# Reordering TensorE's work inside an attention step: router product behind the keys, values one slot later, patches split 3, 6, 6, 3, 4, 2

**Profile.** One profiled execution on the slowest core, in us unless ns is written; L12 is line 12 of the kernel. 1 busy time (PEld: TensorE's weight loads), 2 busy tenths in 40 slices (PEclk: granted clock), 3 DMA queues, 4 the chain that ended last, 5 costly groups with the idle time before them and its releaser, 6 DMA issues. The chain is left out here.

```text
span 2555.2 us, 51802 instructions
## 1 busy us (share of the span) xinstructions
PE 1942.7 (76%) x16288; PEld 1608.1 (63%) x16289; DVE 1719.6 (67%) x4446; ACT 1047.1 (41%) x1657; POOL 1185.5 (46%) x2040
## 2 busy tenths in 40 slices
PE   2788988888889889888889889887529999992000
PEld 2677777777667677677767767775328888882000
DVE  2467767766667677677767667775338889984555
ACT  0134444443444344344434434444226666662222
POOL 1012444444344344344434434444628888884444
PEclk9899999999999999999999999996559999996555
DMA  4445555555555455555545545543156555554675
GB/s 138 135 123 137 149 150 141 153 136 151 137 148 145 134 141 154 140 143 146 144 128 156 147 129 154 142 112 91 54 171 193 188 179 190 186 182 174 262 274 213
DMA packets 198740, 394.24 MB, mean 154 GB/s; under 512 B 45264, under 2 KB 139088, under 8 KB 187856
## 3 DMA queue, kind: packets, MB, share of 16 engines
q1 hardware_dynamic: 161616, 333.93, 44.9%
q0 software_dynamic: 36864, 57.15, 7.4%
HBM read 250.10 MB, written 139.82 MB: 153 GB/s over the span
## 5 line engine op out<-in xcount | busy, mean ns | idle before, releaser
L647 PE MATMUL ps_tok<-w_tok,xk 128*98 128x192 f32 x3072 | 593.3, 338 | 78.0 <-DMA k_aug<-key_rows 44.7
L988 DVE TENSOR_REDUCE maxes<-ps_m 114x4 f32<-114x912 f32 x384 | 422.3, 1100 | 321.8 <-PE ps_m L698 321.5
L647 PEld LDWEIGHTS ps_tok<-w_tok,xk 128*98 128x98 f32 x3072 | 484.6, 168 | 124.0 <-issue 81.7
L547 ACT ACTIVATE probs<-ps_e 114x912 f32<-114x912 f32 x384 | 355.9, 927 | 363.9 <-PE ps_e L722 329.1
L471 POOL DMA_INDIRECT xs_d<-x2p,slot x256 | 293.5, 1147 | 72.4 <-issue 72.4
L1303 POOL DMA_INDIRECT o_d<-o_g,dest x256 | 262.6, 1026 | 71.2 <-issue 55.4
L698 PE MATMUL ps_m<-k_aug,q_aug 49*114 49x228 f32 x1536 | 154.1, 279 | 82.3 <-DMA k_aug<-aug_d 80.9
L400 POOL TENSOR_TENSOR var_eps<-mv,eps 114x2 f32<-114x2 f32 x64 | 12.5, 195 | 407.4 <-DVE mv L1029 407.4
L742 PE MATMUL ps_oy<-probs,v 114*32 114x228 f32 x3072 | 198.2, 378 | 1.2 <-DVE o_n L1007 0.6
L722 PE MATMUL ps_e<-q_aug,k_aug 50*114 50x228 f32 x1536 | 185.0, 320 | 17.8 <-issue 16.2
L722 PEld LDWEIGHTS ps_e<-q_aug,k_aug 50*114 50x114 f32 x1536 | 109.0, 179 | 101.8 <-issue 78.5
(11 more groups left out here) (237 smaller groups left out, 5047.1 us busy)
## 6 DMA issues: line engine op xcount, KB each, us to landing
xk<-in_x_k SPq DMA_DIRECT2D x64, 1176.0 KB, 5.4
aug_d<-qk_c SPq DMA_DIRECT2D x256, 171.0 KB, 3.3
xg<-xs_d SPq DMA_DIRECT2D x64, 544.0 KB
q_aug<-aug_d SPq DMA_DIRECT2D x128, 171.0 KB, 4.2
k_aug<-aug_d SPq DMA_DIRECT2D x128, 171.0 KB, 4.2
parts<-o_d SPq DMA_DIRECT2D x19, 1152.0 KB, 6.6
wd<-in_down_k SPq DMA_DIRECT2D x64, 257.0 KB
q_aug<-aug_d SPq DMA_DIRECT2D x128, 85.5 KB, 3.3
```

The costliest lines, as they stand in the source:

```text
L547: nc.scalar.activation(probs[:, t, pp:pp + 2].rearrange("p a e n -> p e a n"), pair_scores(ps_e), ACT.Exp, scale=SCALE).then_inc(s["exp_do ...
L647: mm = pe.matmul(ps_tok[0:PT, t * E:(t + 1) * E], xk[b][:, k, t * PT:(t + 1) * PT], w_tok[:, k, :], start=(k == 0), stop=(k == KC + KH - 1))
L988: nc.vector.tensor_reduce(maxes[im.par][:, t, :, pp:pp + 2], pair_scores(ps_m), AX.X, ALU.max).then_inc(s["max_read"], 1)
```

**Timings so far.**

| what | value |
|---|---|
| median of 3 runs | 2561.42 us (2558.0 to 2569.46) |
| profiled execution, its time | 2557.03 us |
| its span | 2555.2 us, granted TensorE clock 0.907 |
| TensorE matmuls busy | 1942.7 us (76%) |
| VectorE busy | 1719.6 us (67%) |
| ScalarE busy | 1047.1 us (41%) |
| GpSimd busy | 1185.5 us (46%) |
| patch products, 3072 matmuls | 593.3 us |

**Reference program.**

```python
h = tok(x)                        # 64 images: 196 patches each, 5 shifted copies, 3840 -> 192, layernorm
h = concat([h, txt], axis=1)      # 196 + 32 = 228 tokens of 192
h = h + attn(layernorm(h))        # 12 heads of 16; softmax; out @ Wproj.T
h = h + ffn(layernorm(h))         # router gelu(x @ w1 + b1) @ w2 + b2, top 2 of 8 experts, 192 -> 256 -> 192

# attention
attn = einsum('bnhd,bmhd->bhnm', q, k) * SCALE
attn[..., 1:, 0] = -inf
out = einsum('bhnm,bmhd->bnhd', softmax(attn), v).reshape(b, n, c) @ Wproj.T
```

**Change tried.** On TensorE, in slot one, `router_hidden` comes directly behind `queries_keys(at[2], 1)`, and the first three patches move to the end of the slot, behind `attend(at[5], 2)`. `values(at[2])` moves from the end of slot three to slot four, behind that slot's scores. The 24 patches are split 3, 6, 6, 3, 4, 2 over the slots instead of 3, 6, 4, 4, 4, 3. On ScalarE, `weights(at[4], 3)` comes ahead of `read_values(at[2])`.

```diff
--- before.py
+++ after.py
@@ -597,10 +597,11 @@
                     weights(at[4], 2)
                 if at[6].live:
                     high_x2(at[6])
+                if at[4].live:
+                    weights(at[4], 3)
                 if at[2].live:
                     read_values(at[2])
                 if at[4].live:
-                    weights(at[4], 3)
                     read_attended(at[4], 0)
                 if at[5].live:
                     high_output(at[5])
@@ -825,11 +826,11 @@
                 scores(at[3], 2, 0)
                 if at[2].live:
                     queries_keys(at[2], 1)
-                patches(0, 3)
+                if at[7].live and at[7].par == 1:
+                    router_hidden(at[7], at[2])
                 if at[5].live:
                     attend(at[5], 2)
-                if at[7].live and at[7].par == 1:
-                    router_hidden(at[7], at[2])
+                patches(0, 3)
 
                 scores(at[3], 3, 1)
                 patches(3, 9)
@@ -843,14 +844,14 @@
                     turn_x2(at[6], at[2])
 
                 scores(at[3], 4, 2)
-                patches(9, 13)
+                patches(9, 15)
+
+                scores(at[3], 5, 3)
                 if at[2].live:
                     values(at[2])
-
-                scores(at[3], 5, 3)
                 if at[4].live:
                     attend(at[4], 0)
-                patches(13, 17)
+                patches(15, 18)
                 if at[5].live:
                     turn_output(at[5], at[2], at[6])
 
@@ -859,14 +860,14 @@
                 scores(at[2], 0, 4)
                 if at[1].live:
                     turn_tokens(at[1])
-                patches(17, 21)
+                patches(18, 22)
                 if at[5].live:
                     project_output(at[5], at[4])
 
                 scores(at[2], 1, 5)
                 if at[1].live:
                     queries_keys(at[1], 0)
-                patches(21, 24)
+                patches(22, 24)
                 if at[4].live:
                     attend(at[4], 1)
```

**Effect.** Change in run time: +1.6%.

The changed kernel takes 2601.93 us (median of 4 runs, 2586.03 to 2611.75) against 2559.71 us before (2551.61 to 2569.46). The ratio is 1.0157, 95% interval 1.0094 to 1.0221: slower by over 0.5%, where 2547 us was forecast.

A forecast was written before the change was run, and what follows sets the result against it. The prediction took the closed loop through the keys' load, 24.62 us a step, to bound the attention stage. Gains left over of 11 and 3 us gave 2561.4 - 14 = 2547 us, range 2528 to 2566.

The forecast's parts named there:

- The waits for the attended output and the biased patches vanish: TensorE, attention stage: the mean 1.06 us wait should nearly vanish, and most of the 1.03 us one be covered.
- The wait for the router's hidden layer was to stay: TensorE, attention stage: this wait stays, because ScalarE's GELU follows its exponential of the next slot.
- What is removed returns as a wait for the keys: Attention stage: most of the about 90 us removed returns, since the stretch ends on the keys' load.
- The longer wait is free: Attention stage: the loop closes in 24.62 us without the removed waits, so a longer keys' wait adds no time.
- the loop's three legs: Keys to residual, on to low parts, then through memory to the next keys: 3.34 + 8.61 + 12.67 = 24.62 us.
- The gains left over: Attention stage: 11 us from 10 to 12 steps with keys already there, perhaps 3 us from an earlier load start.
- stores of h1 and x2 that delay the keys' load: Stores start over 1 us earlier; keys' load 0.3 us later in each of 64 steps gives 2580 us; slower 0.09.

**Why the prediction was wrong.**

The prediction had four steps.

**The waits for the attended output and the biased patches vanish: right.** In 1400 us of the attention stage they fell from 54.1 and 28.9 us to 0.5 and 6.3 us. The wait for the router's hidden layer was to stay and did, 21.3 and 18.6 us.

**What is removed returns as a wait for the keys: right.** The step is a closed loop: the keys arrive from device memory, TensorE does the maxima, four patches and the output product, VectorE adds the residual and works on to the low parts of the next queries and keys (what their rounded copies leave over), these go out to memory and come back as the next keys. Neither removed wait lies where it sets that loop. The wait for the keys grew from 50.5 to 123.4 us, 73 us for the 76 us removed.

**The longer wait is free: wrong, and this is the step that failed.** The prediction took the loop's three legs as constants: 3.34 us from the keys to the residual, 8.61 us from there to the low parts, 12.67 us from these to the next keys. That step of 24.62 us was a short one, the mean was 27.00 us, but the second and third legs did keep their lengths: the second took 8.42 us on average before and 8.45 us after, the third 13.31 and 13.37 us, in router steps 16.70 and 16.49 us. The first did not. Behind an idle stretch of some 2.5 us the granted clock fell from 1.0 to 0.5 (2.4 to 1.2 GHz) in most steps, and the eight patch matmuls that follow took 2.40 us instead of 1.47 us. The leg from the keys to the residual took 4.63 us on average instead of 3.54 us. The clock fell in it in 36 of 51 steps instead of 4 of 53; in these 36 it took 5.17 us, in the other 15 it took 3.34 us. On average the leg grew by 1.1 us, and the whole step by 1.05 us. This is the main cause of the slowdown from 2559.7 to 2601.9 us. As a rough cross-check, an estimate: the granted clock from 250 to 1700 us went from 0.98 to 0.94; 0.04 less is 8% more of the time at half clock, 116 us, which costs at most half of that, 58 us, against 1.05 us in some 52 steps, 55 us, which is what the traced executions differ by.

The Trainium skill, TensorE: Matmul & The Clock Gate, section "Part 1: The HAM clock gate", says that the slow clock is the default and that activity releases it, and its section "HAM oscillation" describes a kernel in which each wait for a DMA sends the next burst off at the slow clock. The windows here agree in 36 of 51 steps: 1.00 up to the wait at 1033.92 us, 0.52 behind it; in the other 15 the clock stayed up.

Two experiments test this. With the old wait for the attended output put back into the changed kernel and no work moved, the ratio to the kernel before was 1.0029 (0.9999 to 1.0059) instead of 1.0157. A kernel with one more wait was faster; its idle time was split, the wait for the keys fell from 123.4 to 75.6 us, and the clock fell in the leg in 22 of 52 steps instead of 36 of 51. With four patches moved ahead of the keys, everything else as changed, it took 2475.8 us against 2566.9 us of the kernel before: the patches fill part of the wait and are gone from the leg, which took 2.39 us. This shows that the leg sets the step.

**The gains left over: not seen.** About 11 us were expected from steps in which the keys were already there, and 3 us from an earlier start of the next image's load. Before, the keys were already there in 5 of 53 steps; in the changed kernel TensorE waited for them in all 51, and no gain of either kind shows in the mean step, which grew. The way from the low parts to the keys was shorter by 0.21 us at best, in router steps (16.49 instead of 16.70 us).

The prediction gave a slower kernel a chance of 0.09 and named as the strongest way to it stores of h1 and x2 that delay the keys' load. That was not what happened: the time from the low parts to the keys did not grow. The possibility was named, the cause was not.

Two things stay open. Each half of the change alone costs about as much as the whole (ratio 1.0109 for the new order of router, attended product and first patches, 1.0143 for the later values with the new split and ScalarE's order, 1.0157 for both); why the halves overlap was not settled beyond the growth of the wait for the keys in both, by 36 and 39 us. And it is not known what decides whether the clock falls: with ten unread matmuls in the wait the longest wait for the keys was 1.5 us, and yet the clock fell in the leg in 15 of 51 steps; four of them cut the wait from 123.4 to 74.2 us, and left the clock at 0.95 and the ratio at 1.0116.

**What to carry to other kernels.**

Where a loop across several engines sets the step, waits removed outside that loop come back as a longer wait on it. On TensorE that need not be neutral: here several short waits were cheaper than one long one, because the clock fell more often behind the long one, and what followed that wait lay on the loop. So find the loop first, across memory if need be, then put work that the loop does not need into its wait, and take it off the leg behind it: here hiding 76 us of waits elsewhere cost 1.6%, and four patches moved on top of that by a few lines brought the kernel to 3.5% below the one before.

**What the hardware showed that was not expected.**

- The clock falls on waits that look harmless: in the changed kernel it fell behind 28 of the 30 waits for the keys of 2.5 us and more, behind 4 of 11 from 2 to 2.5 us and 4 of 8 from 1 to 2 us; in the kernel before, behind 3 of 26 from 1 to 2 us. The wait just ahead of it is thus not all that counts.
- Clock and time go together within one kernel too: the kernel before took 2564.0 us in a run at a mean granted clock of 0.908 and 2592.35 us in one at 0.899.
- Small matmuls can cost more than their columns say: ten fp32 products of 56 columns took 2.44 us at a granted clock of 1.00, 0.24 us each, where 0.1 us had been worked out from the patch matmuls of 192 columns (0.17 us each). The trace has 20 passes for the ten, and each comes with a weight load of 128x128 of its own (0.19 us each in the trace, overlapping).
